# Attention and experts in one kernel: four projections as three rounded products of high and low parts, keys and values fused, PE's order changed

## What was changed

The inputs and weights of the four projections are split in a high part, rounded to fp32r, and a low part, the rest. ScalarE makes the high parts, GpSimd the low part of x, VectorE those of the weights. Each product becomes high x high + high x low + low x high. Keys and values of a 128-token chunk are one product of 256 columns, with both biases in the bias product (two of 512 columns per block instead of one). PE takes the queries and gate after the turning of y, and the output projection ahead of the key-value product. VectorE drops the separate value bias and takes its operations in another order. ScalarE and GpSimd have their last four iterations unrolled instead of two.

```diff
         def _(sp):
             def attention(i, par):
                 if live(i):
-                    wait(sp, s_gps, i - 1)
+                    wait(sp, s_xTl, i - 1)
                     sp.dma_start(xTb[:, par, :], xT[bass.ds(i, 1)].rearrange("o p n -> p (o n)")).then_inc(s_xT[par], 16)
...
# GpSimd
                     wait(pool, s_veps, b + 1)
                     pool.tensor_tensor(rstd[:, q], veps[:, q], neghalf[:, 0:TPB], ALU.pow).then_inc(s_rstd, 1)
+                if live(i + 1):
+                    low_inputs(i + 1, 1 - par)
+
+            def low_inputs(n, r):
+                pool.wait_ge(s_xTh, n + 1)
+                wait(pool, s_gps, n - 1)
+                pool.tensor_tensor(xTl[:, r], xTb[:, r], xTh[:, r].bitcast(F32), ALU.subtract).then_inc(s_xTl, 1)
+
+            low_inputs(0, 0)
+            sweep(pool, attention, LAG + 2, stop=NB - 2)
...
# ScalarE
+            act.wait_ge(s_wproj, 16 * NPROJ)
+            act.activation(wkvgh[:, :], wkvg_s[:, :], ACT.Copy).then_inc(s_wh, 1)
+            act.activation(wqh[:, :], wq_s[:, :], ACT.Copy).then_inc(s_wh, 1)
...
+            def high_inputs(n, r):
+                act.wait_ge(s_xT[r], landed(n, r))
+                wait(act, s_gps, n - 1)
+                act.activation(xTh[:, r], xTb[:, r], ACT.Copy).then_inc(s_xTh, 1)
 
             def attention(i, par):
                 b, q = i - 1, 1 - par
                 if live(i):
-                    wait(act, s_kps, i + 1)
+                    wait(act, s_kvps, i + 1)
                     wait(act, s_kf, i - 1)
-                    act.activation(nk[:, par], psK[:, :].rearrange("p (t d) -> p t d", d=D), ACT.Relu, scale=-1.0).then_inc(s_nk, 1)
+                    act.activation(nk[:, par], psK, ACT.Relu, scale=-1.0).then_inc(s_nk, 1)
+                    wait(act, s_kbps, i - 1)
+                    act.activation(v1[:, par, :, 0:D], psV, ACT.Copy).then_inc(s_v, 1)
                     wait(act, s_nk, i + 1)
                     act.activation(nk[:, par], nk[:, par], ACT.Exp, scale=-1.0).then_inc(s_ek, 1)
-                    wait(act, s_vps, i + 1)
-                    wait(act, s_kbps, i - 1)
-                    act.activation(v1[:, par, :, 0:D], psV[:, :].rearrange("p (t d) -> p t d", d=D), ACT.Copy).then_inc(s_v, 1)
...
                     act.activation(gateT_b[:, par], psG[:, :], ACT.Tanh, bias=hgbias[:, :], scale=0.5).then_inc(s_gate, 1)
+                if live(i + 1):
+                    high_inputs(i + 1, 1 - par)
                 if live(i - 2):
...
# VectorE
-                if live(i):
-
-                    wait(dve, s_ek, i + 1)
-                    wait(dve, s_kbps, i - 1)
-                    dve.scalar_tensor_tensor(kf[:, par], psK[:, :].rearrange("p (t d) -> p t d", d=D), 1.0, nk[:, par],
-                                             ALU.add, ALU.max).then_inc(s_kf, 1)
                 if live(b):
                     wait(dve, s_gate, b + 1)
                     wait(dve, s_ytps, b + 1)
                     wait(dve, s_ops, b - 1)
                     dve.scalar_tensor_tensor(yT[:, q], gateT_b[:, q], 1.0, psYT, ALU.add, ALU.mult).then_inc(s_yT, 1)
                 if live(i):
+
+                    wait(dve, s_v, i + 1)
+                    wait(dve, s_ek, i + 1)
+                    wait(dve, s_kbps, i - 1)
+                    dve.scalar_tensor_tensor(kf[:, par], psK, 1.0, nk[:, par], ALU.add, ALU.max).then_inc(s_kf, 1)
                     wait(dve, s_eq, i + 1)
                     wait(dve, s_ndps, i - 1)
                     dve.scalar_tensor_tensor(qf[:, par], psQ[:, :], q1bias[:, :], nq[:, par], ALU.add, ALU.max).then_inc(s_qf, 1)
...
-                    wait(dve, s_kbps, i + 1)
-                    wait(dve, s_ndps, i - 1)
-                    wait(dve, s_kvks, i)
-                    dve.tensor_tensor(kvh[:, :], kb_kv[:, 0:D], headmask, ALU.mult).then_inc(s_kvh, 1)
-                    dve.tensor_scalar(kvks[:, par, D:ND], headsel2, kb_kv[:, D:D + 1], None, ALU.mult)
-                    dve.wait_ge(s_bv, 1)
-                    wait(dve, s_kvh, i + 1)
-
-                    dve.scalar_tensor_tensor(kvks[:, par, 0:D], bv_s[:, :], kb_kv[:, D:D + 1], kvh[:, :], ALU.mult, ALU.add).then_inc(s_kvks, 1)
                 if live(b):
...
                     dve.tensor_tensor(x1[:, q], psOT[:, :].rearrange("p (t d) -> p t d", t=TPB), xb[:, q], ALU.add).then_inc(s_r, 1)
+                if live(i):
...
+                    wait(dve, s_kbps, i + 1)
+                    wait(dve, s_ndps, i - 1)
+                    dve.tensor_scalar(kvks[:, par, D:ND], headsel2, kb_kv[:, D:D + 1], None, ALU.mult)
+                    dve.tensor_tensor(kvks[:, par, 0:D], kb_kv[:, 0:D], headmask, ALU.mult).then_inc(s_kvks, 1)
+                if live(b):
                     wait(dve, s_r, b + 1)
...
# PE
+            def product(ps, lhs, rhs, first, last):
+
+                pe.matmul(ps, lhs[0], rhs[0], start=first, stop=False)
+                pe.matmul(ps, lhs[0], rhs[1], start=False, stop=False)
+                return pe.matmul(ps, lhs[1], rhs[0], start=False, stop=last)
+
+            def keys_values(par):
+
+                for h in range(2):
+                    pe.matmul(psKV[:, h, :], onespair[:, :], bpair[:, :], start=True, stop=False)
+                    for a in range(2):
+                        chunk = slice((h * 2 + a) * P, (h * 2 + a + 1) * P)
+                        last = product(psKV[:, h, a * 2 * D:(a + 1) * 2 * D], (xTh[:, par, chunk], xTl[:, par, chunk]),
+                                       (wkvgh[:, 0:2 * D], wkvgl[:, 0:2 * D]), False, a == 1)
+                return last
...
-                    pe.wait_ge(s_xT[par], landed(i, par))
+                    wait(pe, s_xTl, i + 1)
                     wait(pe, s_kf, i)
-                    project(psK, i, par, 0, True).then_inc(s_kps, 1)
                     wait(pe, s_v, i)
-                    project(psV, i, par, 1).then_inc(s_vps, 1)
-                    wait(pe, s_qf, i)
-                    pe.matmul(psQ[:, :], wq_s[:, :], xTb[:, par], start=True, stop=True).then_inc(s_qps, 1)
-                    wait(pe, s_gate, i)
-                    pe.matmul(psG[:, :], wkvg_s[:, 2 * D:3 * D], xTb[:, par], start=True, stop=True).then_inc(s_gps, 1)
+                    keys_values(par).then_inc(s_kvps, 1)
...
                     last.then_inc(s_ytps, 1)
+                if live(i):
+                    wait(pe, s_qf, i)
+                    product(psQ[:, :], (wqh[:, :], wql[:, :]), (xTh[:, par], xTl[:, par]), True, True).then_inc(s_qps, 1)
+                    wait(pe, s_gate, i)
+                    product(psG[:, :], (wkvgh[:, 2 * D:3 * D], wkvgl[:, 2 * D:3 * D]), (xTh[:, par], xTl[:, par]), True, True).then_inc(s_gps, 1)
                 if live(i - 2):
...
                     last.then_inc(s_x1tps, 1)
+                if live(b):
+                    wait(pe, s_yT, b + 1)
+                    wait(pe, s_x1Ts, b)
+                    for a in range(TPB):
+                        last = pe.matmul(psOT[:, a * D:(a + 1) * D], yT[:, q, a * P:(a + 1) * P], wo_s[:, :], start=True, stop=True)
+                    last.then_inc(s_ops, 1)
                 if live(i):
                     wait(pe, s_kf, i + 1)
...
                     last.then_inc(s_kbps, 1)
-                if live(b):
-                    wait(pe, s_yT, b + 1)
-                    wait(pe, s_x1Ts, b)
-                    for a in range(TPB):
-                        last = pe.matmul(psOT[:, a * D:(a + 1) * D], yT[:, q, a * P:(a + 1) * P], wo_s[:, :], start=True, stop=True)
-                    last.then_inc(s_ops, 1)
                 if live(i - 2):
```

More of the change, by code:

```diff
@@ L71, in constants, with program @@
     return c
-def program(nc, x, xT, wq, wkvg, wo, bcols, brow, bv, bo, consts, iota, gateT, wsgu, wsd, wgu, wd, out):
+def program(nc, x, xT, wq, wkvg, wo, bcols, brow, bo, consts, iota, gateT, wsgu, wsd, wgu, wd, out):
     with ExitStack() as ctx:
@@ L176, in program @@
         onespair = sb("onespair", [33, P], F32R)
-        bv_s = sb("bv_s", [P, D])
+        with (nc.sbuf_tensor("xTh", [P, 2, SEQ], F32R) as xTh, nc.sbuf_tensor("xTl", [P, 2, SEQ], F32R) as xTl,
+              nc.sbuf_tensor("wkvgh", [P, 3 * D], F32R) as wkvgh, nc.sbuf_tensor("wkvgl", [P, 3 * D], F32R) as wkvgl,
+              nc.sbuf_tensor("wqh", [P, D], F32R) as wqh, nc.sbuf_tensor("wql", [P, D], F32R) as wql):
+            pass
+        sums_more, late_more = sb("sums_more", [P, 2, FT, D]), sb("late_more", [P, FT, D])
         bo_s = sb("bo_s", [P, TPB, D])
@@ L193, in program @@
         nq, qf = at([P, 2, SEQ]), at([P, 2, SEQ])
-        kvh = at([P, D])
         kvks = at([P, 2, D + HEADS])
@@ L246, in program @@
         sums.append(S[:, :, :, :].rearrange("p g c e -> p (g c e)").rearrange("p (t d) -> p t d", d=D))
-        sums_more = sb("sums_more", [P, 2, FT, D])
         sums += [sums_more[:, n] for n in range(2)]
@@ L254, in program @@
             late += [at([P, FT, D]) for _ in range(n)]
```

(62 more changed lines are left out.)

## The program it belongs to

```python
q = (x @ wq_w + wq_b).reshape(B, N, H, Hd)
k = (x @ wk_w + wk_b).reshape(B, N, H, Hd)
v = (x @ wv_w + wv_b).reshape(B, N, H, Hd)
gate = jax.nn.sigmoid(x @ wg_w + wg_b)
q = feature_map(q)     # where(x > 0, x + 1, exp(x))
k = feature_map(k)
kv = jnp.einsum('bnhd,bnhe->bhde', k, v)
z = 1.0 / (jnp.einsum('bnhd,bhd->bnh', q, k.sum(axis=1)) + 1e-06)
scores = jnp.einsum('bnhd,bhde,bnh->bnhe', q, kv, z)
return gate * scores.reshape(B, N, D) @ out_w + out_b
...
x = _layernorm(x + attention(x))
```

## Where the time went without the edit

| what | before |
|---|---|
| median of 3 runs | 701.27 us (698.26 to 701.43) |
| profiled execution, its time | 698.38 us |
| its span | 696.5 us |
| PE, DVE, ACT, POOL busy, share of the span | 81%, 68%, 38%, 58% |
| 101 to 129 us: PE, DVE, ACT, POOL busy of 28.00 us | 27.80, 25.04, 15.67, 9.87 us |
| granted PE clock in that stretch | 1.00 |
| one iteration, L1031 at 87.64 to L1031 at 96.64 us | 9.00 us |
| within it: L1046 (queries) to L1048 (gate) to L1055, starts | 89.96, 90.82, 91.68 us |
| L1201 to L1202 to L1203 (three fp32r products, 512 columns), starts | 401.77, 402.00, 402.23 us |

### One profiled run, no edit

How to read it: one execution, slowest core, us unless ns; L and a number is a source line. 1 busy time by engine, 2 the same in 40 slices (tenths; PEclk the granted TensorE clock), 3 DMA queues, 4 the chain that set the end, 5 groups by cost and what they waited for, 6 DMA issues and landing times. The chain is left out here.

```text
span 696.5 us, 10863 instructions
## 1 busy us (share of the span) xinstructions
PE 564.7 (81%) x3464; PEld 459.7 (66%) x3464; DVE 473.7 (68%) x1164; ACT 266.1 (38%) x477; POOL 403.4 (58%) x394
## 2 busy tenths in 40 slices
PE   5999999995778777799999999999999999991000
PEld 4788888863445454578888877889877888881000
DVE  2888889985999998555555565554565555655295
ACT  3455555545234333433333234323333233330065
POOL 1223333323345456775777777777777777867374
PEclk9999999996899999989999999999999999996555
DMA  6133332313996554732443233443239635883774
GB/s 205 47 92 90 90 88 78 79 58 111 155 248 193 168 167 152 210 90 82 133 129 127 77 120 124 129 129 125 74 116 335 191 99 146 194 204 28 149 200 151
DMA packets 137947, 93.75 MB, mean 135 GB/s; under 512 B 23858, under 2 KB 126386, under 8 KB 137908
## 3 DMA queue, kind: packets, MB, share of 16 engines
q1 hardware_dynamic: 125456, 70.10, 36.1%
q0 software_dynamic: 12160, 23.09, 12.5%
q10 hardware_dynamic: 292, 0.07, 0.1%
HBM read 54.43 MB, written 38.80 MB: 134 GB/s over the span
## 5 line engine op out<-in xcount | busy, mean ns | idle before, releaser
L509 POOL DMA_INDIRECT picking<-rows,idx x128 | 122.4, 957 | 38.9 <-issue 38.6
L522 POOL DMA_INDIRECT rows<-work,idx x104 | 103.8, 998 | 43.3 <-issue 28.7
L907 DVE TENSOR_TENSOR hT<-work,bank 128x512 f32<-128x512 f32 x128 | 87.7, 685 | 59.6 <-PE bank L1203 48.2
L1233 PE MATMUL bank<-work,hT 128*128 128x128 f32 x1024 | 119.3, 275 | 0.0
L1233 PEld LDWEIGHTS bank<-work,hT 128*128 128x128 f32 x1024 | 118.0, 192 | 1.2
L1201 PE MATMUL bank<-xgTh,wguh 128*128 128x512 f32 x256 | 103.8, 405 | 17.1 <-DVE hT L907 17.0
L631 ACT ACTIVATE work<-bank 128x512 f32<-128x512 f32 x128 | 76.6, 599 | 100.2 <-PE bank L1203 99.9
L1203 PE MATMUL bank<-xgTh,wgul 128*128 128x512 f32 x256 | 100.5, 393 | 0.0
L1202 PE MATMUL bank<-xgTl,wguh 128*128 128x512 f32 x256 | 100.3, 392 | 0.0
L932 DVE TENSOR_TENSOR xgTl<-bank,xgTh 128x512 fp32r<-128x512 f32 x32 | 22.1, 691 | 79.7 <-ACT xgTh L641 79.7
L1201 PEld LDWEIGHTS bank<-xgTh,wguh 128*128 128x128 f32 x256 | 48.4, 189 | 35.9 <-issue 20.2
(11 more groups left out here) (172 smaller groups left out, 1008.9 us busy)
## 6 DMA issues: line engine op xcount, KB each, us to landing
rows<-zeros SPq DMA_DIRECT2D x24, 512.0 KB, 4.9
rows<-work SPq DMA_DIRECT2D x32, 256.0 KB, 2.4
work<-in_wgu SPq DMA_DIRECT2D x16, 512.0 KB, 3.6
work<-rows SPq DMA_DIRECT2D x16, 512.0 KB, 4.0
work<-in_xT SPq DMA_DIRECT2D x16, 256.0 KB, 2.8
work<-in_x SPq DMA_DIRECT2D x16, 256.0 KB, 3.1
work<-in_wd SPq DMA_DIRECT2D x16, 256.0 KB, 3.8
rows<-X SPq DMA_DIRECT2D x8, 512.0 KB, 5.0
```

Source lines behind the costliest of these rows:

```text
L509: pool.indirect_dma_start(out=xg[:, e % NXG, a, 0:last - first], out_offset=None, in_=rows[acc_of(e) // 2 if carries(e) else 0], in_offset ...
L522: pool.indirect_dma_start(out=table, out_offset=where, in_=eo[:, e % 2, a, :], in_offset=None, element_offset=at).then_inc(s_scat[acc_of(e ...
L907: dve.tensor_tensor(hT[:, k % IC, part], gg[:, k % 2], psUU[k % 2][:, :], ALU.mult).then_inc(s_h, 1)
L1233: last = pe.matmul(psX[h][:, a * D:(a + 1) * D], hT[:, m, chunk], wd_s[:, q, m, :], start=(m == 0), stop=(m == IC - 1))
```

## Timing with the edit

Run time went up by 16.0%.

The changed kernel takes 812.26 us, median of 4 runs (811.29 to 815.05), against 701.08 us (698.26 to 701.43): ratio 1.160, 95% interval 1.156 to 1.164. That is 111 us more. The prediction said 786 us, 758 to 822.

The account below looks back on a forecast made before the run. A ring through GpSimd, PE, ScalarE and VectorE was to bound the attention stage at 14.0 us a block against PE's 9.0: 75 us over 15 blocks, plus 4 for preparation and 6 for the clock, giving 786 us (758 to 822, 8 in 10).

Parts of the forecast that it names:

- the ring: Attention loop: next block's low part waits through GpSimd, PE, ScalarE and VectorE on the block before; 14.0 us against 9.0.
- the clock: PE in the attention loop, busy some 62% of the time: gaps of 2.5 us may cost clock now and then; 6 us added.
- one stretch: Profile stretch of the kernel before, where the clock held at 64% PE busy; basis for the small clock allowance.
- Keys and values: Ring term on PE: bias, keys and values estimated at 2.2 us; L1033 took 2.05 before, without the bias.
- ScalarE's part: Ring term: ScalarE from L567 to the end of L588, 4.17 us before, 4.8 with the new copy.
- the way from output projection to statistics: Ring term: output projection and key-value product 2.1, two short VectorE operations 0.5, statistics and sums 1.4: 4.0 us.
- The longer preparation: Work before the loop over the blocks: claimed to add 4 us.
- Cheaper products: Attention projections on PE: three rounded products cost less than one unrounded; about 4.0 us falls to an estimated 3.6.
- PE's new order: Output projection, now ahead of the key-value product, waits for ScalarE's copy of the turned x1 and so closes the ring.

## Review

### Why the prediction was right, and where it was short

The prediction gave 786 us with a range up to 822; 812.3 us were measured.

**The main cause.** The low part of the next block closes a ring. The keys and values wait for GpSimd's subtraction; the subtraction stands, in GpSimd's order, behind the reciprocal deviation of the block before; that waits for VectorE's statistics, these for the output projection, this for ScalarE's copy of the turned x1, and that copy stands behind ScalarE's work on the present keys, values and queries. The prediction named this ring and summed it to 14.0 us a block against the 9.0 us at which PE set the period. With PE's gaps filled with unused products, so that its clock stayed at 1.00, the ring took 14.08 us from one subtraction to the next, and the kernel 773.8 us, 73 us over the kernel before. With nothing but the copy, the subtraction and PE's wait for it put into the kernel before (and ScalarE's and GpSimd's last iterations unrolled as in the changed kernel), its products and the orders on PE and VectorE as they were, the time was 782.0 us, 81 us more. With the subtraction alone moved ahead of the statistics in the changed kernel it fell from 812.3 to 777.5 us, and in the kernel before with that wait from 782.0 to 753.0 us. Opening the ring gives back only 35 and 29 us, since another ring stands close behind, 12.5 us a block in the changed kernel at full clock.

**The step that was mis-sized: the clock.** The prediction added 6 us for it, from one stretch in which PE was busy 64% of the time at 1.00, and said that gaps of 2.5 us might cost it now and then. They cost it in every block. PE waits 1.9 us for the subtraction, and behind this wait the keys and values were granted half the clock, or little more, in each of 14 blocks: they took about 4.8 us to ScalarE's start, against 2.8 us at full clock. The output projection, behind waits of 1.0 to 2.0 us, ran at half clock in three blocks, which took 17.8 to 18.1 us. The mean period became 16.7 us, 2.6 more than the ring at full clock: 2.0 for the keys and values, the rest for that output projection and for ScalarE, which waits for slow queries. Filling both gaps with unused products brought the clock to 1.00 and gave back 38.5 us; that is the clock's share of the 111 us, where the prediction had 6. The stretch that it was judged by was a favorable one: in the same trace of the kernel before, the clock stood at 0.50 from 160 to 166 us, with PE busy 2.85 of 6 us. The Trainium skill, page "TensorE: Matmul & The Clock Gate", section "HAM oscillation — how this bites in real kernels", describes a loop whose waits for DMA, of some 3 to 5 us, send the array back to half clock, so that each burst starts slow. This trace shows the same behind shorter waits: 1.00 in the 2.1 us before the wait at 127.5 us, 0.50 behind its end at 129.4 us.

**Terms of the ring.** Keys and values were estimated at 2.2 us and took 2.77 at full clock; ScalarE's part was put at 4.8 and took 4.43; the way from output projection to statistics at 4.0, and took 3.8. The errors cancel, so that 14.0 was met so closely is in part luck. The longer preparation was put at 4 us; the first product starts 4.2 us later.

**Cheaper products.** The prediction had the projections fall from about 4.0 to 3.6 us. At full clock they did not. Before, bias, keys and values took 2.32 us (starts 87.64 to 89.96) and queries and gate 1.72 (to 91.68), 4.04 together. In the kernel with filled gaps the starts of the first bias product and of the next transpose are 134.31 and 136.88 us, 2.57; queries and gate take 1.47 (123.14 to 124.61); again 4.04. The second bias product, at 0.42 us from its start to the next product's, eats what the rounded products save. The loss does not rest on this, since PE no longer sets the period; of the bias products only what stands ahead of ScalarE's start counts, within the 2.8 us of the ring.

**PE's new order.** The prediction said that the output projection, now ahead of the key-value product, closes the ring. It doesn't: the ring closes in the kernel before with the new wait alone, where the key-value product comes first. With the subtraction early, putting that order back gave 785.7 us against 777.5, no gain, though at a lower clock (0.869 against 0.897 over the run).

**What is left after the first ring.** With the subtraction early and the gap filled, the kernel took 757.3 us, still 57 us over the kernel before. A second ring then sets 12.5 us a block: fused keys and values, which ScalarE gets only when both are whole; ScalarE's order with the new copy, which can wait for the landing of x (in 10 of the 12 iterations between 40 and 200 us, 5.0 us together); the output projection; and the numerators, before which PE can't start the next block. How these parts share that remainder was not separated.

### What to carry to other kernels

A helper operation that takes 0.6 or 1.3 us on an engine that is half idle is not free: ask what stands ahead of it in that engine's order, and whether what it feeds is needed for what it stands behind. If so, the period is the length of the ring and no longer the busiest engine's work. Follow the ring once around with durations from the timeline, and reckon PE's parts in it at half clock too where PE waits just before them, as the slow end of a range (here 14.0 us a block at full clock, 16.7 measured); then look for the next ring before expecting that the one fix brings the time back.

### What the runs showed of the hardware

Unused work made the kernel faster: 17 more products of 512 columns in each block raised PE's busy time from 617.8 to 627.9 us and brought the time from 812.3 to 773.8 us, since the granted clock stayed at 1.00 in the loop.

Waits of equal length did not always lower the clock. In the changed kernel the output projection followed a wait of 1.98 us and took 1.13 us, as at full clock (start 122.78 us), and in the next block it followed a wait of 1.95 us and took 1.83 us (start 139.32 us). What decides between the two was not found.

Less idle time did not always mean more clock. With the subtraction early and the key-value product put into PE's gap ahead of the output projection, PE was busy 35.35 of 40 us at 0.68 of the clock, against 30.50 of 40 us at 0.74 with the subtraction early alone. Part of the greater busy time is the half clock itself, so the two can't be told apart from these windows, and the cause is open.

Three rounded products of 512 columns start 0.23 us apart each at full clock (123.46, 123.68 and 123.91 us in the kernel with filled gaps), 0.43 at half (135.15 and 135.58 us in the changed kernel), and come to 0.7 us for one projection; the unrounded product took 0.86 (starts 89.96 and 90.82 us in the kernel before).
